# Layer 0 of a two-layer scan block: another order of TensorE's sums, ScalarE's softplus one state later, work banks handed over one by one

## What was changed

TensorE adds states at other places in the pass (SUMS0 gives, for a state n of the pass, which states back are added there; for other n it is 4), and starts the next pass's sum at state 4. ScalarE's softplus for the next pass comes after the decay of state 2 and not of state 1, and its collecting at state 4 and not 6. The delta projection, the turns with their scalings, and the waits of the spreads go bank by bank.

```diff
-POOL_LAG, SUM_LAG = 3, 4
+POOL_LAG = 3
+SUMS0 = {0: (4,), 1: (4, 3), 2: (3,), 3: (), 4: (), 5: (5, 4)}
+LAST_SUM, FIRST_TERM = 2, 4
...
+            def dt_by_halves(b, i, j):
+                pe.wait_ge(S[ev(last_xd(0, i))], at(ev(last_xd(0, i)), last_xd(0, i), b))
+                for h in range(2):
+                    step = ("dt", 0, i, j) if h else ("dt_half", i, j)
+                    wait_free(h)
+                    nc.tensor.matmul(bank[:, WORK[h], :], wdt[XR:XR + R, i % 2, j * P:(j + 1) * P],
+                                     xdbl[XR:XR + R, halves(h)], start=True, stop=True).then_inc(
+                        S["mm"], note("mm", step))
+                    free[h] = ("ev", step, b)
...
             def spread_c(b, i, j, n):
-                wait_free(0, 1)
...
                 for h in range(2):
+                    wait_free(h)
                     ins = nc.tensor.matmul(bank[:, WORK[h], :], pick_row[:, N + n:N + n + 1].broadcast_to([XR, P]),
...
             def turn_state(b, g):
-                wait_free(0, 1)
                 pe.wait_ge(S["scan"], at("scan", UNITS[g], b))
-                for k in range(CHUNKS):
-                    ins = nc.tensor.matmul(whole(WORK[0])[:, k * P:(k + 1) * P],
-                                           state0[:, g % STATES, k * P:(k + 1) * P], identity[:, :],
-                                           start=True, stop=True, is_transpose=True)
-                ins.then_inc(S["turned"], note("turned", UNITS[g]))
-                free[0] = free[1] = ("scaled", UNITS[g], b)
+                for h in range(2):
+                    wait_free(h)
+                    for k in range(CHUNKS // 2):
+                        cut = slice((h * CHUNKS // 2 + k) * P, (h * CHUNKS // 2 + k + 1) * P)
+                        ins = nc.tensor.matmul(whole(WORK[0])[:, cut], state0[:, g % STATES, cut], identity[:, :],
+                                               start=True, stop=True, is_transpose=True)
+                    ins.then_inc(S["turned"], note("turned", (UNITS[g], h)))
+                    free[h] = ("scaled", (UNITS[g], h), b)
...
             def scans0(b):                                            # TensorE
-                for g in range(len(UNITS) + SUM_LAG):
+                for g in range(len(UNITS) + LAST_SUM + 1):
...
-                    if n == SUM_LAG + 1:
-                        begin_sums(b, i, j)
...
-                            dt_proj(b, 0, p[1], p[2])
+                            dt_by_halves(b, p[1], p[2])
...
-                    if n == SUM_LAG + 1:
-                        sum_states(b, g - SUM_LAG - 1)
-                    if g >= SUM_LAG and n != SUM_LAG:
-                        sum_states(b, g - SUM_LAG)
+                    if n == FIRST_TERM:
+                        begin_sums(b, i, j)
+                    for lag in SUMS0.get(n, (4,)):
+                        if 0 <= g - lag < len(UNITS):
+                            sum_states(b, g - lag)
...
+            def take_dt_by_halves(b, i, j):                           # ScalarE
+                for h in range(2):
+                    take(b, ("dt", 0, i, j) if h else ("dt_half", i, j), delta0[:, j, halves(h)], h)
...
             def scale_state(b, g):
...
-                act.wait_ge(S["turned"], at("turned", (i, j, n), b))
-                for k in range(CHUNKS):
...
-                ins.then_inc(S["scaled"], note("scaled", (i, j, n)))
+                for h in range(2):
+                    act.wait_ge(S["turned"], at("turned", ((i, j, n), h), b))
+                    for k in range(h * CHUNKS // 2, (h + 1) * CHUNKS // 2):
...
+                    ins.then_inc(S["scaled"], note("scaled", ((i, j, n), h)))
...
             def scans0(b):                                            # ScalarE
...
-                        if n == SUM_LAG + 2 and i * J + j > 0:
-                            collect(b, i * J + j - 1)
...
-                        take_dt(b, p[1], p[2])
+                        take_dt_by_halves(b, p[1], p[2])
+
+                    if g < len(UNITS) and n == FIRST_TERM and i * J + j > 0:
+                        collect(b, i * J + j - 1)
...
-                    if g < len(UNITS) and n == 1 and 2 <= ahead < PASSES:
+                    if g < len(UNITS) and n == 2 and 2 <= ahead < PASSES:
                         softplus(b, ahead // J, ahead % J)
```

More of the change, by code:

```diff
@@ L606, in sum_states @@
                 if by_turn(i, j, n):
-                    pe.wait_ge(S["scaled"], at("scaled", (i, j, n), b))
+                    pe.wait_ge(S["scaled"], at("scaled", (UNITS[g], 1), b))
                     slot = TURNED.index((i, j, n)) % TURNS
@@ L925, in scale_state @@
                     act.wait_ge(S["sum"], at("sum", TURNED[t - TURNS], b))
-                act.wait_ge(S["turned"], at("turned", (i, j, n), b))
-                for k in range(CHUNKS):
-                    cut = slice(k * P, (k + 1) * P)
-                    ins = nc.scalar.activation(state_turned[:, t % TURNS, cut], whole(WORK[0])[:, cut],
-                                               ACT.Identity, scale=c_turned[:, i % 2, k, n:n + 1])
-                ins.then_inc(S["scaled"], note("scaled", (i, j, n)))
+                for h in range(2):
+                    act.wait_ge(S["turned"], at("turned", ((i, j, n), h), b))
+                    for k in range(h * CHUNKS // 2, (h + 1) * CHUNKS // 2):
+                        cut = slice(k * P, (k + 1) * P)
+                        ins = nc.scalar.activation(state_turned[:, t % TURNS, cut], whole(WORK[0])[:, cut],
+                                                   ACT.Identity, scale=c_turned[:, i % 2, k, n:n + 1])
+                    ins.then_inc(S["scaled"], note("scaled", ((i, j, n), h)))
             def collect(b, pass_):
```

## The program it belongs to

```python
delta = softplus(dts @ dt_projs_weight + dt_projs_bias)
def step(h, inp):                       # over the L = 1024 pixels of a path
    ul, dl, bl, cl = inp
    dA = exp(dl[..., None] * A)
    h = dA * h + (dl * ul)[..., None] * bl[:, :, None, :]
    y = einsum('bkdn,bkn->bkd', h, cl)
    return (h, y)
```

## The kernel as it stood

| what | value |
|---|---|
| time, median of 3 (lowest to highest) | 15616.14 us (15596.47 to 15628.25) |
| the profiled execution, its time beside its span | 15598.88 us, 15597.0 us |
| VectorE (DVE) busy | 13975.7 us (90%) |
| GpSimd (POOL) busy | 13678.6 us (88%) |
| TensorE (PE) busy | 12065.7 us (77%) |
| ScalarE (ACT) busy | 10298.3 us (66%) |
| mean granted clock of TensorE | 0.893 |
| chain that ended last, by engine | POOL 38%, DVE 17%, PE 16%, issue 15%, DMA 7%, ACT 6% |

### Its profile

One profiled execution on the slowest core, in us unless ns is written; L12 is line 12 of the kernel. 1 busy time (PEld: TensorE's weight loads), 2 busy tenths in 40 slices (PEclk: granted clock), 3 DMA queues, 4 the chain that ended last, 5 costly groups with the idle time before them and its releaser, 6 DMA issues.

```text
span 15597.0 us, 137387 instructions
## 1 busy us (share of the span) xinstructions
PE 12065.7 (77%) x45056; PEld 6526.8 (42%) x45056; DVE 13975.7 (90%) x8019; ACT 10298.3 (66%) x13827; POOL 13678.6 (88%) x5828
## 2 busy tenths in 40 slices
PE   6777877778777787777877878777787777877778
PEld 4443344433444334443344433444334443344433
DVE  8998988989899898998989989899898998989988
ACT  5666766667666676666766667666676666766667
POOL 7997979979899798997889978899789997899978
PEclk8898988989889898898988889889898898988989
DMA  5662255622565225662256622566226662265522
GB/s 184 210 208 97 86 184 208 209 94 86 184 213 209 93 84 189 211 212 89 81 196 210 214 84 78 203 210 210 83 76 210 208 208 81 75 208 208 208 80 76
DMA packets 687758, 2440.08 MB, mean 156 GB/s; under 512 B 78268, under 2 KB 100040, under 8 KB 687048
## 3 DMA queue, kind: packets, MB, share of 16 engines
q1 hardware_dynamic: 687048, 2431.29, 45.0%
HBM read 2415.26 MB, written 15.73 MB: 156 GB/s over the span
## 4 chain that ended last, share of the span: by engine, by line
POOL 38%; DVE 17%; PE 16%; issue 15%; DMA 7%; ACT 6%; DVEq 0%; POOLq 0%; SPq 0%; ACTq 0%
POOL room L1166 21%; DMA room<-bc_rows 7%; POOL room L1209 6%; DVE room L1335 6%; DVE room L1400 5%; PE bank L705 4%; POOL room L1201 3%; POOL room L1212 3%; POOL room L1175 3%; DVE room L1343 2%; PE bank L449 2%; POOL room L1156 2%; PE bank L616 2%; PE bank L610 2%; DVE u L1292 1%
## 5 line engine op out<-in xcount | busy, mean ns | idle before, releaser
L1166 POOL TENSOR_TENSOR room<-room 128x1024 f32<-128x1024 f32 x3072 | 7158.7, 2366 | 0.6
L1335 DVE TENSOR_TENSOR_SCAN room<-bank,room 128x1024 f32<-128x1024 f32 x3072 | 6882.9, 2274 | 212.6 <-ACT bank L911 98.0
L911 ACT ACTIVATE bank<-room,a 128x1024 f32<-128x1024 f32 x3072 | 3409.6, 1126 | 835.8 <-DVE room L1335 816.8
L705 PE MATMUL bank<-room,identity 128*128 128x512 f32 x6144 | 3011.2, 641 | 855.6 <-DVE room L1420 732.8
L1400 DVE TENSOR_TENSOR_SCAN room<-bank,room 128x1024 f32<-128x1024 f32 x1536 | 3430.8, 2273 | 54.0 <-POOL room L1209 33.4
L616 PE MATMUL bank<-identity,room 128*128 128x128 f32 x19456 | 2754.0, 291 | 4.1 <-DVE room L1343 4.1
L1343 DVE TENSOR_TENSOR room<-room,bank 128x1024 f32<-128x1024 f32 x1728 | 2074.6, 1201 | 758.0 <-PE bank L569 753.8
L616 PEld LDWEIGHTS bank<-identity,room 128*128 128x128 f32 x19456 | 2482.3, 152 | 511.1 <-issue 214.4
L705 PEld LDWEIGHTS bank<-room,identity 128*128 128x128 f32 x6144 | 1203.3, 204 | 2663.7 <-issue 1269.6
L1209 POOL TENSOR_TENSOR room<-room 128x1024 f32<-128x1024 f32 x768 | 2238.9, 2938 | 59.9 <-ACT room L1031 30.4
L1175 POOL TENSOR_TENSOR room<-room 128x1024 f32<-128x1024 f32 x704 | 1663.9, 2364 | 342.9 <-DVE room L1335 341.6
(11 more groups left out here) (131 smaller groups left out, 11438.9 us busy)
## 6 DMA issues: line engine op xcount, KB each, us to landing
room<-bc_rows SPq DMA_DIRECT2D x4544, 512.0 KB, 4.5
wx<-in_w_x SPq DMA_DIRECT2D x65, 162.0 KB
bc_rows<-xdbl SPq DMA_DIRECT2D x72, 128.0 KB, 4.5
pictures<-in_x SPq DMA_DIRECT2D x8, 768.0 KB, 8.8
out_x<-pictures SPq DMA_DIRECT2D x8, 768.0 KB, 7.6
weights<-in_w_in SPq DMA_DIRECT2D x16, 288.0 KB, 6.5
room<-in_w_in SPq DMA_DIRECT2D x16, 288.0 KB, 5.3
room<-in_w_out SPq DMA_DIRECT2D x16, 288.0 KB, 5.9
```

Source lines behind the costliest of these rows:

```text
L705: ins = nc.tensor.matmul(dst, identity[:, :], rhs, start=(q == 0), stop=(q == Q - 1))
L911: nc.scalar.activation(whole(DECAY0[g % 2]), delta0[:, j, :], ACT.Exp, scale=a0[:, col:col + 1]).then_inc(S["decay"], note("decay", (i, j, ...
L1166: nc.gpsimd.tensor_tensor(source0[:, g % SOURCES, :], du0[:, (i * J + j) % 2, :], b_ring0[:, g % BROWS, :], ALU.mult).then_inc(S["source"] ...
L1335: nc.vector.tensor_tensor_scan(run(state0[:, g % STATES, :]), run(whole(DECAY0[g % 2])), run(source0[:, g % SOURCES, :]), 0.0, ALU.mult, A ...
```

## Expected

GpSimd and VectorE were taken to bound layer 0 together. VectorE's gains of 1.2 and 0.5 us per pass were cut to 0.95 us, 185 us over 192 passes, giving 15430 us, range 15340 to 15550 us.

## Measured

The kernel now needs 1.7% less time.

| | before | after |
|---|---|---|
| time, median | 15618.88 us (4 runs) | 15353.67 us (4 runs, 15347.31 to 15355.73) |
| ratio, with its 95% interval | | 0.9832 (0.9815 to 0.9849) |
| profiled span | 15597.0 us | 15353.9 us |
| VectorE busy | 13975.7 us | 13974.8 us |
| GpSimd busy | 13678.6 us | 13679.9 us |

The kernel became 265 us faster by the medians, 262 us by the ratio. Both busy engines do the same work as before, so what went is waiting. The page after, costliest groups (busy, mean ns of one | idle before, and what ended it): L1355 is VectorE's scan (L1335 before), L1363 its weighing (L1343 before), L1195 GpSimd's weighing (L1175 before).

The account below looks back on a forecast made before the run.

Parts of the forecast that it names:

- GpSimd is nearly full, and that its wait for scans caps the gain: In layer 0 GpSimd idles only 342.9 us for VectorE's scans, so a quicker VectorE can win back no more.
- TensorE's sum behind the delta projection is the main term: Putting the 2.81 us sum between delta projection and spread ahead of the projection was to save 1.2 us per pass.
- handing over bank by bank only hides part of ScalarE's copy and scalings: Banks handed over singly hide part of ScalarE's copy and scalings; included in the 1.2 us per pass, no separate size.
- the softplus, one decay later, meets more slack: With a weighing between scans 2 and 3, most of VectorE's 9.9 us decay wait goes, 0.5 us per pass.
- somewhat over half of the wait comes back: VectorE gains 1.7 us per pass, but GpSimd-bound passes gain nothing; 0.95 us over 192 passes gives 185 us.
- bunched sums and a low clock could make spreads late: Sums bunched behind state 5, none behind 3 and 4, idle TensorE; about 15690 us; chance of slower by over 0.2%: 0.05.

## Looking back

### Why the prediction was right and where it missed

The main cause of the measured outcome is that GpSimd, which makes the sources of all scans and weighs some of the scanned states, hardly waits any more for VectorE's scans in the middle of layer 0. Before, it waited 256 us outside the starts of images, 196 us of it ahead of its weighing of state 2; after, 30 and 25 us. With the starts counted in, the wait fell from 342.9 to 120.9 us, 222 us of the 243 us of the profiled spans. In 900 us inside layer 0 GpSimd was busy for 876.1 us before and for 898.2 us after, so shorter waits have next to nothing left to win there.

*That GpSimd is nearly full, and that its wait for scans caps the gain:* right. When VectorE's weighings were cut to half of the pixels on top of the change, 870 us of VectorE's busy time went, the span fell by only 94 us, and GpSimd's wait was zero outside the starts of images (900.0 us busy of 900 us inside layer 0, VectorE 764.6 us). The cap of 342.9 us was too high, though: 85.5 us of it stands at starts of images and stayed (90.5 us after).

*That TensorE's sum behind the delta projection is the main term, 1.2 us per pass:* this is the step that failed. The stall did go, and by more than forecast: from 359.9 to 66.0 us, or 1.7 us for each of 176 weighings counted there. The transposed sum that was to stay in the way at half the time takes 1.18 us in place of 2.81 us, as forecast. But all this bought little. With the sums left at their old places and the other two parts kept, that stall is still 297.5 us, and the kernel takes 15377.01 us, against 15353.67 us for the whole change and 15618.88 us before. A stall of VectorE costs time here only as far as it makes GpSimd wait. The one behind the projection falls mostly behind state 2 (the projection stands in the place of state 2, or of state 6 in one pass of three), and GpSimd has then four sources and two products to make before its next weighing. So it was not free, since the new order alone still won 134 us, but other parts do most of the same.

*That handing over bank by bank only hides part of ScalarE's copy and scalings:* under-sized. It was no term of its own in the sum, and alone it won 187 us, the most of the three. In its trace the stall behind turns fell from 71.7 to 23.6 us, that for a decay from 98.0 to 38.1 us, that behind projections by 48 us, and GpSimd's wait at state 2 from 196.5 to 86.8 us. That the decay came earlier because the scaling of state 14, ahead of it on ScalarE, began a bank earlier is argued from the order of work, not shown by a run. The part also repairs what the new order does: order and softplus without it have stalls of 219.5 us behind turns, and with it 100.7 us.

*That the softplus, one decay later, meets more slack, and most of 0.5 us per pass goes:* it went where it stood, but about half of it came back elsewhere. Before, VectorE waited 98.0 us for decays, all of it ahead of the scans of state 2. The rows show what stood in the way: a table load of 1.28 us, the softplus of 1.15 us and a second load of 1.28 us on ScalarE, from 4426.04 to 4429.80 us.

```profile
4426.04 1.28 ACT L894 ACT_TABLE_LOAD   x1
...
4427.34 1.15 ACT L894 ACTIVATE room<-room,dtb 128x1024 f32<-128x1024 f32 x1
...
4428.50 1.28 ACT L911 ACT_TABLE_LOAD   x1
...
4429.80 2.16 ACT L911 ACTIVATE bank<-room,a 128x1024 f32<-128x1024 f32 x2
...
4430.95 2.29 DVE L1335 TENSOR_TENSOR_SCAN room<-bank,room 128x1024 f32<-128x1024 f32 x1 [0.58 <-ACT bank L911]
```

The later softplus alone brings these 98.0 us to 0.2 us. In the changed kernel none is left at state 2, but 52.4 us stand at other states, 37.9 us of them at 47 scans of state 5. In all 47 ScalarE does its collecting (1.00 us) right before the decay, and the change moved that collecting from state 6 to state 4:

```profile
4405.72 1.00 ACT L956 ACTIVATE room<-bank 128x1024 f32<-128x1024 f32 x1
4406.62 2.14 ACT L930 ACTIVATE bank<-room,a 128x1024 f32<-128x1024 f32 x2
...
4407.76 4.47 DVE L1355 TENSOR_TENSOR_SCAN room<-bank,room 128x1024 f32<-128x1024 f32 x2 [0.88 <-ACT bank L930]
```

What the later softplus is worth was under-sized: alone it won 128 us by the ratio. Its profiled execution is 92 us shorter than that of the kernel before, and GpSimd's wait 83 us shorter, 74 us of it at state 2, directly behind the scan that was held up. Most of the other 36 us lies between executions: the profiled one of the kernel before, 15598.88 us, was a quick one, against a median of 15629.47 us beside this run. The Trainium skill's page "ScalarE: Activation LUTs", in "What ACT_TABLE_LOAD costs", puts a switch at about 1283 ns of load and 1380 ns of drain. The trace agrees on the load and not on the drain: the softplus starts 1.30 us after the load begins, within 0.02 us of its end.

*That somewhat over half of the wait comes back, 0.95 us in each of 192 passes:* mis-sized. It measured 265 / 192 = 1.38 us. Of GpSimd's wait outside the starts of images, 1.33 us per pass, 1.18 us went, nearly all: the discount for passes in which GpSimd doesn't wait was taken twice, since the wait of 1.3 us per pass was already a mean over them. Some 20 us at the ends of layer 0 were not counted either. (192 times 0.95 us is also 182 and not 185 us.) The forecast of 15430 us was therefore 76 us too high; 15353.67 us lies within the range of 15340 to 15550 us, near its lower end.

*That bunched sums and a low clock could make spreads late:* this happened, and is still there. With the new order alone, VectorE's stalls behind turns grew from 71.7 to 184.1 us, those at state 5 from 20.2 to 133.6 us. Worked out from the timelines, the turns of state 4 took 1.11 us on average before, at a mean granted clock of 0.97 and behind 0.54 us of idle time; with the new order alone 1.56 us, at 0.72 and behind 1.84 us; with the whole change 1.48 us, at 0.75 and behind 2.13 us. It didn't decide the sign, because the other gains were larger.

### What to carry to other kernels

Where two engines feed each other and one is almost full, measure a stall by how much longer it makes the full engine wait, and at which instruction, and not by its own length; the largest stall of the other engine may be nearly free. Parts that shorten the same wait don't add up: here 134, 187 and 128 us alone made 262 us together, and two of them reached 252 us. A run that takes a large piece of work off the second engine shows in one step how much is left to win there.

### What the runs showed of the hardware that was not expected

With the new order and the later softplus, but without the handing over bank by bank, a turn of eight transposes took 1.94 us at a granted clock of 0.50, behind 1.53 us in which TensorE had nothing to do, and 1.06 us at a clock of 1.00 some 12 us later in the same pass, behind a gap of 1.69 us. So the gap just before it does not by itself tell whether the clock has fallen. Moving sums about on TensorE moved the slow places: the summing of scaled states took 646 ns a matmul after the change in the stretch of 4100 to 5000 us, where it had taken 718 ns before, while a transpose of the turns went from 283 to 301 ns.
